# A transformer stage's four instruction lists put in another order, on eight Trainium2 cores

**Profiler page.** The page is one execution under the profiler, slowest core; times in us unless marked ns, Lnnn a source line. Parts: engine busy times, 40 slices in busy tenths (PEclk is TensorE's granted clock), DMA queues, the critical chain, the costliest instruction groups (busy, mean ns, idle before and its releaser), DMA issues. The chain is left out here.

```text
span 961.5 us, 37605 instructions; the slowest of 8 cores (954.2 to 961.5 us)
## 1 busy us (share of the span) xinstructions
PE 831.4 (86%) x14714; PEld 673.5 (70%) x14714; DVE 837.0 (87%) x3314; ACT 665.1 (69%) x2474; POOL 477.7 (50%) x480
## 2 busy tenths in 40 slices
PE   6668999989989998998999877888888888888686
PEld 2346778878878887887888755766776777776553
DVE  7567998999898899989989438999999999999675
ACT  2136999999998998998999834555554555555333
POOL 1199989989988998998998310000000000000112
PEclk9667999999999999999999975555555555555599
DMA  5102022020311202121020010000000000000000
GB/s 151 51 14 77 13 75 70 22 65 13 89 40 38 78 14 64 24 78 60 12 79 13 13 30 4 4 5 4 4 5 4 4 5 4 4 5 4 1 1 11
DMA packets 16560, 30.11 MB, mean 31 GB/s; under 512 B 4200, under 2 KB 7296, under 8 KB 16384
## 3 DMA queue, kind: packets, MB, share of 16 engines
q1 hardware_dynamic: 16384, 27.71, 10.7%
HBM read 21.15 MB, written 0.26 MB: 22 GB/s over the span
## 5 line engine op out<-in xcount | busy, mean ns | idle before, releaser
L1790 DVE TENSOR_SCALAR sb_rec_scaled_w<-sb_keep_lru_w,sb_rec_state 128x128 f32<-128x128 f32 x1024 | 246.0, 280 | 1.5
L838 ACT ACTIVATE sb_lay_prob<-ps_lay_bankS,sb_lay_nmax,sb_lay_rn 128x128 f32<-128x128 f32 x384 | 170.8, 470 | 7.9 <-DVE sb_lay_nmax L1139 6.8
L968 POOL TENSOR_TENSOR sb_lay_rn<-sb_lay_floor,sb_keep_power 128x8 f32<-128x8 f32 x96 | 160.0, 1667 | 4.2
L581 PE MATMUL ps_lay_bankA<-sb_keep_wqkv,sb_lay_xs 128*128 128x512 f32 x432 | 145.1, 449 | 19.6 <-DVE sb_lay_xs L1074 10.0
L1836 DVE TENSOR_TENSOR_SCAN sb_rec_state<-sb_rec_factor,sb_rec_state 128x2 f32<-128x2 f32 x1024 | 143.2, 159 | 9.8 <-ACT sb_rec_factor L1696 5.1
L976 POOL TENSOR_TENSOR sb_lay_rot<-sb_lay_rot,sb_lay_rotb 128x512 f32<-128x512 f32 x96 | 124.6, 1309 | 0.4 <-DVE sb_lay_rotb L1096 0.4
L581 PEld LDWEIGHTS ps_lay_bankA<-sb_keep_wqkv,sb_lay_xs 128*128 128x128 f32 x432 | 75.6, 202 | 39.0 <-DVE sb_lay_rotb L1096 18.3
L1483 PE MATMUL ps_keep_a0even<-sb_rec_factor,sb_rec_scaled_w 128*32 128x1 f32 x2040 | 72.9, 202 | 27.5 <-ACT sb_rec_factor L1696 7.3
L1483 PE MATMUL ps_keep_a0odd<-sb_rec_factor,sb_rec_scaled_w 128*32 128x1 f32 x2048 | 73.3, 202 | 23.7 <-DVE sb_rec_scaled_w L1790 4.1
L1696 ACT ACTIVATE sb_rec_factor<-ps_keep_a0even 128x1 f32<-128x1 f32 x256 | 43.8, 171 | 67.8 <-PE ps_keep_a0even L1483 64.2
L1483 PEld LDWEIGHTS ps_keep_a0even<-sb_rec_factor,sb_rec_scaled_w 128*32 128x32 f32 x2040 | 51.2, 140 | 51.2 <-DVE sb_rec_scaled_w L1790 34.8
(11 more groups left out here) (353 smaller groups left out, 2179.7 us busy)
## 6 DMA issues: line engine op xcount, KB each, us to landing
sb_keep_wraw<-att_wqkv SPq DMA_DIRECT2D x36, 256.0 KB, 5.3
sb_keep_vmix<-sb_keep_vtok SPq DMA_DIRECT2D x48, 128.0 KB, 2.3
sb_lay_wo<-att_wo SPq DMA_DIRECT2D x6, 512.0 KB, 4.5
sb_lay_w<-ffn_w SPq DMA_DIRECT2D x6, 384.0 KB, 4.9
sb_keep_wraw<-moe_w SPq DMA_DIRECT2D x6, 256.0 KB, 4.6
sb_lay_w<-ffn_w SPq DMA_DIRECT2D x6, 192.0 KB, 4.8
sb_keep_scale<-att_scale SPq DMA_DIRECT2D x6, 128.0 KB, 5.3
sb_keep_lru_w<-lru_w SPq DMA_DIRECT2D x1, 576.0 KB, 8.8
```

Source lines behind the costliest of these rows:

```text
L581: last = pe.matmul(bank[:, :], xs[a][:, i % 2, :], wqkv[c][:, j, :], start=(n == 0), stop=(n == 2))
L838: last = act.activation(prob[:, place, :], bankS[:, q % 2, k * P:(k + 1) * P], ACT.Exp, bias=nmax[:, place:place + 1], scale=rn[:, i % 2, ...
L968: pool.tensor_tensor(rn[:, i % 2, j, :], floor[:, i % 2, j, :], keep["power"][:, 0:1].broadcast_to([P, HB]), ALU.pow).then_inc(rn_done, 1)
L1790: dve.tensor_scalar(scaled_w[n][:, t % 2, :], w[:, W_HF[n], :], v[n][:, t:t + 1], None, ALU.mult).then_inc(kept_scaled[n], 1)
```

**Starting point.**

| | before |
|---|---|
| time, median of 3 runs | 963.74 us (960.39 to 999.0) |
| profiled execution, its own time | 963.55 us |
| span of that execution, slowest core | 961.5 us |
| spans of the eight cores | 954.2 to 961.5 us |
| busy share of the span: PE, DVE, ACT, POOL | 86%, 87%, 69%, 50% |
| granted TensorE clock, mean of the slowest core | 0.792 |

**Reference program.**

```python
for i in range(DEPTH):                                   # DEPTH = 6, width 128, 16 heads of 64
    x = attn_layer(shift_tokens(x), Wqkv[i], q_scale[i], k_scale[i], Wo[i]) + x
    x = ffn_layer(shift_tokens(x), ln_g[i], ln_b[i], W1[i], b1[i], W2[i], b2[i]) + x
# attn_layer: qkv = x @ Wqkv; q, k l2-normed per head, scaled, rotated;
#   softmax over the own window of 32 tokens and the one before; (attn @ v) @ Wo
# ffn_layer: layernorm, a, gate = split(xn @ W1 + b1); (a * gelu(gate)) @ W2 + b2
# shift_tokens: the second half of the features comes from the token before
```

**Patch.** The calls are the same, with the same operands and the same waits on what they read and overwrite; their places in the four lists and their lags are others. TensorE's `output` moves from the middle of the list to its end, behind the last values and turns; the six projections, two of which stood close to one another, now stand with turns, scores and values between them; GROUPS follows the new order of turns. VectorE's `rotate` is split into its two halves, `rotate_cos` and `rotate_sin`, so that other calls can stand between them. The calls that prepare the next stage (`entry...`) move too; they run for two units, at the end of the stage. The diff, with the `entry` calls and blank lines left out:

```diff
@@ -481,9 +481,9 @@
             return s - lag if 0 <= s - lag < ITEMS else None
-        GROUPS = [("u", 0, 5), ("t", 0, 2), ("t", 1, 2), ("t", 2, 2),
-                  ("p", 0, 3), ("p", 1, 3), ("t", 3, 2), ("p", 2, 3),
-                  ("p", 3, 3)]
+        GROUPS = [("t", 2, 2), ("t", 1, 2), ("p", 2, 3), ("t", 3, 2),
+                  ("p", 3, 3), ("u", 0, 4), ("t", 0, 1), ("p", 1, 2),
+                  ("p", 0, 2)]
         def place(name, j, i):
@@ -745,50 +745,50 @@
                 last.then_inc(y_ps, 1)
             for s in steps():
-                project_qk(s, 3, 2)
-                scores(s, 1, 3)
-                gates(s, 5)
-                ups(s, 5)
...
-                values(s, 1, 4)
-                project_v(s, 0, 2)
-                turn_qk(s, 0, 2)
-                ffn_output(s, 5)
+                project_v(s, 1, 2)
...
+                turn_qk(s, 2, 2)
+                project_qk(s, 0, 1)
+                mean(s, 4)
+                project_qk(s, 1, 1)
                 turn_qk(s, 1, 2)
-                project_v(s, 1, 2)
-                output(s, 4)
-                turn_qk(s, 2, 2)
-                turn_p(s, 0, 3)
-                project_qk(s, 0, 1)
+                scores(s, 0, 2)
...
-                mean(s, 4)
-                project_qk(s, 1, 1)
+                project_qk(s, 2, 1)
+                variance(s, 4)
...
-                scores(s, 0, 2)
-                turn_p(s, 1, 3)
+                turn_p(s, 2, 3)
                 turn_qk(s, 3, 2)
-                variance(s, 4)
-                project_qk(s, 2, 1)
+                values(s, 0, 3)
+                spread(s, 4)
...
-                turn_p(s, 2, 3)
-                values(s, 0, 3)
-                spread(s, 4)
                 turn_p(s, 3, 3)
+                project_qk(s, 3, 1)
+                gates(s, 4)
+                ups(s, 4)
+                scores(s, 1, 2)
+                project_v(s, 0, 1)
...
+                values(s, 1, 3)
+                turn_qk(s, 0, 1)
+                ffn_output(s, 4)
+                turn_p(s, 1, 2)
...
+                turn_p(s, 0, 2)
+                output(s, 3)
         @block.scalar
         def _(act):
@@ -895,45 +895,45 @@
             for s in steps():
...
-                copy_p(s, 3, 4)
-                gelu(s, 0, 5)
-                square(s, 3, 2)
-                gelu(s, 1, 5)
-                gelu(s, 2, 5)
-                next_weights(s, (2, 3), 2)
-                copy_o(s, 1, 4)
-                exponentials(s, 2, 3)
-                copy_qk(s, 0, 2)
-                copy_qk(s, 1, 2)
-                exponentials(s, 3, 3)
+                    entry.act_square(act, u)
...
+                copy_p(s, 2, 4)
+                copy_qk(s, 3, 3)
+                exponentials(s, 0, 3)
+                affine(s, 5)
+                exponentials(s, 1, 3)
+                copy_p(s, 3, 4)
+                copy_o(s, 0, 4)
+                gelu(s, 0, 5)
+                gelu(s, 1, 5)
+                gelu(s, 2, 5)
+                square(s, 3, 2)
+                next_weights(s, (2, 3), 2)
...
+                copy_o(s, 1, 4)
+                copy_qk(s, 0, 2)
+                exponentials(s, 2, 3)
+                copy_p(s, 1, 3)
+                exponentials(s, 3, 3)
+                copy_p(s, 0, 3)
+                square(s, 0, 1)
+                copy_qk(s, 2, 2)
+                centred_square(s, 4)
...
-                copy_qk(s, 2, 2)
-                square(s, 0, 1)
+                next_weights(s, (0, 1), 1)
                 next_weights(s, (4, 5), 2)
-                copy_p(s, 0, 3)
...
                 square(s, 1, 1)
-                centred_square(s, 4)
...
-                next_weights(s, (0, 1), 1)
-                copy_p(s, 1, 3)
-                copy_qk(s, 3, 2)
-                exponentials(s, 0, 2)
-                exponentials(s, 1, 2)
-                copy_p(s, 2, 3)
+                copy_qk(s, 1, 2)
                 square(s, 2, 1)
-                affine(s, 4)
-                copy_o(s, 0, 3)
         @block.gpsimd
         def _(pool):
@@ -1018,30 +1018,30 @@
             for s in steps():
                 if s == 5:
                     b3_parts()
+                ln_root(s, 7)
+                floors(s, 0, 4)
...
+                add(s, 0, 4)
+                floors(s, 1, 4)
+                add(s, 1, 4)
+                floors(s, 2, 4)
                 root(s, 0, 4)
-                add(s, 0, 4)
-                add(s, 1, 4)
+                root(s, 1, 4)
+                root(s, 2, 4)
+                add(s, 2, 4)
+                table_of(s, 3)
+                norm(s, 2, 4)
+                floors(s, 3, 4)
...
-                floors(s, 1, 4)
-                root(s, 1, 4)
-                floors(s, 2, 4)
-                add(s, 2, 4)
-                root(s, 2, 4)
-                norm(s, 2, 4)
                 add(s, 3, 4)
-                floors(s, 3, 4)
                 root(s, 3, 4)
+                normalise(s, 2, 5)
                 norm(s, 3, 4)
-                normalise(s, 2, 5)
                 normalise(s, 3, 5)
-                table_of(s, 2)
-                floors(s, 0, 3)
-                ln_root(s, 6)
         @block.vector
         def _(dve):
@@ -1073,7 +1073,10 @@
                 for part, src in halves(x, i % UNITS):
                     dve.tensor_tensor(xs[LO][part, i % 2, :], src, xs[HI][part, i % 2, :].bitcast(F32), ALU.subtract).then_inc(xs_done, 1)
-            def rotate(s, j, lag):
+            def heads_of(bank):
+                return bank[:, :].rearrange("p (h e) -> p h e", e=DH)
+            def rotate_cos(s, j, lag):
                 i = item(s, lag)
                 if i is None:
                     return
@@ -1085,16 +1088,21 @@
                 if i >= 2:
                     dve.wait_ge(t_ps, copies("t", j, i - 2) + 1)
-                part = bankA[j % 2][:, :].rearrange("p (h e) -> p h e", e=DH)
                 cos = tab[:, l % 2, u, j // 2, 0, :].unsqueeze(1).broadcast_to([P, HB, DH])
-                dve.tensor_tensor(rot[:, i % 2, j, :].rearrange("p (h e) -> p h e", e=DH), part, cos, ALU.mult).then_inc(rot_cos, 1)
+                dve.tensor_tensor(rot[:, i % 2, j, :].rearrange("p (h e) -> p h e", e=DH), heads_of(bankA[j % 2]), cos, ALU.mult).then_inc(rot_cos, 1)
+            def rotate_sin(s, j, lag):
+                i = item(s, lag)
+                if i is None:
+                    return
+                l, u = divmod(i, UNITS)
                 need(dve, added, i * NQK + j - 1)
                 H2 = DH // 2
                 for a, c in ((0, H2), (H2, 0)):
                     sin = tab[:, l % 2, u, j // 2, 1, a:a + H2].unsqueeze(1).broadcast_to([P, HB, H2])
                     last = dve.tensor_tensor(rotb[:, j % 2, :].rearrange("p (h e) -> p h e", e=DH)[:, :, a:a + H2],
-                                             part[:, :, c:c + H2], sin, ALU.mult)
+                                             heads_of(bankA[j % 2])[:, :, c:c + H2], sin, ALU.mult)
                 last.then_inc(rot_sin, 1)
             def copy_v(s, j, lag):
@@ -1217,60 +1225,64 @@
             shift_unit(0, 0)
             dve.memset(xa[:, 0:1], 0.0).then_inc(ready, 1)
             for s in steps():
-                rotate(s, 2, 1)
-                maximum(s, 1, 2)
-                hidden(s, 0, 4)
-                hidden(s, 1, 4)
-                offset(s, 1, 2)
-                hidden(s, 2, 4)
-                rotate(s, 3, 1)
-                copy_v(s, 0, 1)
...
+                hidden(s, 0, 4)
+                offset(s, 1, 2)
+                hidden(s, 1, 4)
+                hidden(s, 2, 4)
+                normalise(s, 1, 2)
+                rotate_cos(s, 3, 1)
                 ended(s, 4)
-                next_weights(s, (2, 3), 1)
...
+                rotate_sin(s, 3, 1)
+                copy_v(s, 0, 1)
                 squares(s, 3, 1)
-                copy_v(s, 1, 1)
-                if s - 0:
-                    shift_unit(s, 0)
...
+                if s - 0:
+                    shift_unit(s, 0)
...
                 attended(s, 3)
-                normalise(s, 1, 2)
+                copy_v(s, 1, 1)
+                next_weights(s, (2, 3), 1)
                 invert(s, 1, 2)
...
                 centre(s, 3)
-                rotate(s, 0, 0)
+                rotate_cos(s, 0, 0)
+                rotate_sin(s, 0, 0)
                 squares(s, 0, 0)
                 maximum(s, 0, 1)
                 epsilon(s, 3)
+                squares(s, 1, 0)
                 offset(s, 0, 1)
+                rotate_cos(s, 1, 0)
+                diagonal(s, 3)
+                rotate_sin(s, 1, 0)
+                scaling(s, 3)
+                squares(s, 2, 0)
+                rotate_cos(s, 2, 0)
+                rotate_sin(s, 2, 0)
+                next_weights(s, (4, 5), 1)
+                invert(s, 0, 1)
...
                 next_weights(s, (0, 1), 0)
-                next_weights(s, (4, 5), 1)
-                diagonal(s, 3)
```

(122 more changed lines are left out.)

**Outcome.** Slower: a run takes 1.6% more time than it did.

The kernel took 977.6 us (976.49 to 978.65, 4 runs) against 963.63 us before: ratio 1.0156, interval 1.0127 to 1.0185. It is slower by about 14 us, where 961 us, about 2 us faster, was forecast. The time lies inside the forecast's range of 943 to 987 us; its direction was the wrong one. One of the four runs before, at 999.0 us, fell in a slower state of the chip, in which one die has a lower clock, and the ratio leaves it out.

A forecast was written before the change was run, and what follows sets the result against it. The prediction took the order of four nearly full engine lists as the bound, with TensorE's busy time capping the gain at 22 us. It summed 24 steps times -0.1 us, about -2 us, to 961 us, range 943 to 987 us.

The forecast's parts named there:

- the change removes no work and adds none; it can only give back idle time: In the six layers: work stays the same, so the gain is at most 0.9 us a step, 22 us or 2.3%.
- 24 steps times -0.1 us: The forecast's sum over the layers' steps: each 0.1 us shorter, about -2 us in all, giving 961 us.
- leaving fill, drain and recurrence alone: Outside the layers' steady state: the fill, the drain and the recurrence behind stay as they are, adding nothing to the sum.
- No engine alone is the bound: Layers' steady state: the order of four nearly full lists bounds a 20.0 us step; TensorE busy 19.1, VectorE 18.2 us.
- A wait of about 1 us exchanged for another: Between the second v projection and the projection overwriting its bank: a new wait of about 1 us replaces an old one.
- The way to the other side: Four GpSimd roots together and late output product idle VectorE 1.0 us more a step: 988 us; slower by over 2%: 0.26.

**Why the prediction was wrong.**

**The main cause.** The new lists put VectorE's subtraction of the low halves and its layernorm diagonal beside GpSimd's adds, which hold them up. The first of an item's two subtractions takes 1.28 instead of 0.29 us (a mean of 783 instead of 286 ns for both), the diagonal 977 instead of 282 ns. Weighings of probabilities, weight preparation and copies that adds and multiplies of GpSimd held up before got shorter in exchange. VectorE's busy time a step rose from 18.71 to 19.28 us, and the step from 20.32 to 20.92 us: 0.60 us a step, 14 us in all. The order has its part: in the old one the same busy time (19.26 us, with one GpSimd add moved beside the diagonal) gave a step of 20.41 us and a time of 965.51 us, as VectorE's waits became shorter. In the new one its idle time stayed (1.60 before, 1.65 us after). With only two pairs of neighbours exchanged, GpSimd's last root ahead of its last add and VectorE's diagonal ahead of a rotation, the new lists of TensorE and ScalarE took 965.25 us beside 964.73 us of the kernel before (ratio 1.0008, 0.9986 to 1.0031): the loss is gone, and a gain did not come.

**The step that failed: "the change removes no work and adds none; it can only give back idle time".** It took the durations of the kernel before as fixed. They depend on what the other engine runs at that moment. The profile before already showed it: weighings of probabilities had a mean of 1130 ns, while the timeline had single ones of 0.69 us. A list that moves such instructions changes the busy time too.

**"24 steps times -0.1 us".** The term had the wrong sign: +0.60 us a step instead of -0.1 us. The step itself was read as about 20.0 us from 12 items in 240 us; the starts of the items give 20.32 us, which moves nothing in the sum. The count of about 24 steps was right, and so was leaving fill, drain and recurrence alone: behind the last item one core needed 392 us before and 390 us after.

**"No engine alone is the bound".** This held for the old order. In the new one VectorE's time at these two places sets the step, though VectorE is not busy all the time. In the old order a diagonal made 1.01 us longer cost about 1 us in the kernel (965.51 us beside 964.73 us, ratio 1.0013): weighings behind it got 0.39 us an item shorter, and VectorE's wait for exponentials, 6.3 us in 12 items, vanished. In the new order, with neither instruction beside an add, 0.69 us of VectorE work put ahead of the diagonal cost 15 us (980.54 us), as it brought the diagonal beside an add again (0.90 us); 1.09 us ahead of the subtraction cost 43 us (1008.34 us), as it pushed two copies beside an add (222 to 618 ns each). VectorE's busy time rose by 0.58 and 1.55 us a step, the step by 0.77 and 1.76 us. VectorE waits behind these places in the new order too (7.2 us for scores and 4.2 us for exponentials in 12 items of the kernel after), but in these two runs its idle time did not shrink (1.99 us a step without the added work, 2.18 and 2.20 us with it). It is not shown why; that the scores and exponentials it waits for are themselves late when VectorE is late would explain it.

**"A wait of about 1 us exchanged for another".** In kind this came: TensorE's loads wait for the v copy in each of 12 steps, 5.1 us in all, and ScalarE's wait of 9.8 us for turned probabilities is gone. ScalarE's longest wait is now one of 12.1 us for projections. The size of the wait for the v copy was 0.4 us a step where about 1 us was named, and it does not decide: in the run with both exchanges TensorE's list is the same and the loss is gone.

**The way to the other side.** It named four roots in a row (the list has three in a row and the fourth behind the last add) and the late output product as the danger, with 1.0 us more of idle time on VectorE a step, at 988 us. The side was the right one and the mechanism was not. VectorE did wait for scores, 7.2 us in 12 items, but other waits went, and its idle time a step rose by 0.05 us only (1.60 to 1.65). What grew was its busy time. Moving the last root ahead of the last add gave 6.8 us back. That the time fell inside the forecast's range is luck: no term of it stood for longer instructions.

**Open.** The diagonal moved alone gave nothing (981.64 us beside 977.6 us). The weighings grew by 0.63 us an item, which cancels the 0.69 us saved, but the growth of VectorE's idle time by 0.36 us a step is not explained. Where VectorE's busy time was taken away in the new order, only a part reached the step: 0.27 of 0.69 us with the root moved alone, 0.48 of 0.83 us with both neighbours exchanged. Nor was a run made that removes the hold-up without moving any call; that the cause is VectorE's time and not the place of the two calls rests on the runs that put VectorE time back, and those put back more than they were meant to, as further instructions came beside adds.

**What to carry to other kernels.**

When a change only reorders in-order engines, the durations are not constants: list VectorE's instructions that touch SBUF alone and look in the timeline at what GpSimd runs beside each, before and after. A hold-up costs only what VectorE's waits don't take up, and a wait behind it does not always do so: add a known piece of work at the place, and see whether the engine's idle time shrinks or the step grows. Moving one call may push another into the same trap, so read all groups again after each exchange.

**What the runs showed of the hardware that was not expected.**

A GpSimd add of 128x512 elements (1.28 us) holds up VectorE's two-input SBUF subtraction and its diagonal (a tensor by a scalar) until it ends: 1.25 to 1.29 us instead of 0.29, and 0.97 to 0.99 us instead of 0.28, in every case between 220 and 460 us on eight cores. A weighing that starts inside an add ends about 0.55 us behind it. A GpSimd multiply of 128x512 elements (1.04 us) does the same: in the kernel before, 24 copies of 64x128 elements that started inside one took 0.82 us in the mean, 0.22 us elsewhere. A GpSimd root of 128x8 elements, 1.67 us long, does not: the pair of subtractions took 0.60 us inside it and the diagonal 0.29 us, though the root reads SBUF too. The hold-up is mutual: an add that began 0.15 us behind the start of a weighing on VectorE (0.68 us) took 1.67 us instead of 1.28 us. VectorE instructions that read a PSUM bank, as the v copies, kept their 0.67 to 0.69 us in every run.
